# Perceiver block on one core: layer-norm statistics in TensorE column tiles, and a value stage turned by DMA

**Profile.** How to read it: one execution, slowest core, us unless ns; L and a number is a source line. 1 busy time by engine, 2 the same in 40 slices (tenths; PEclk the granted TensorE clock), 3 DMA queues, 4 the chain that set the end, 5 groups by cost and what they waited for, 6 DMA issues and landing times.

```text
span 2737.4 us, 40236 instructions
## 1 busy us (share of the span) xinstructions
PE 2551.2 (93%) x15404; PEld 1246.8 (46%) x15404; DVE 1358.8 (50%) x1532; ACT 973.1 (36%) x1206; POOL 938.0 (34%) x487
## 2 busy tenths in 40 slices
PE   4999998699999999799999989999988999999999
PEld 1333333355555444244555555554433444444444
DVE  8566667677777511567655556664125221111111
ACT  3221222466666511244355544553113321122111
POOL 5576677566666222400076023343231000000000
PEclk8999999899999999899999999999999999999999
DMA  3011111555555421011131111111110111111111
GB/s 121 25 47 49 45 36 64 139 118 118 117 120 117 85 113 54 23 44 51 44 56 46 38 36 35 34 39 41 46 46 31 54 46 54 54 46 54 54 69 61
DMA packets 208073, 169.08 MB, mean 62 GB/s; under 512 B 173312, under 2 KB 177152, under 8 KB 207888
## 3 DMA queue, kind: packets, MB, share of 16 engines
q1 hardware_dynamic: 190256, 164.99, 21.5%
q0 software_dynamic: 1088, 2.16, 0.6%
q10 hardware_dynamic: 16672, 1.12, 0.4%
HBM read 128.32 MB, written 6.36 MB: 49 GB/s over the span
## 4 chain that ended last, share of the span: by engine, by line
PE 66%; issue 14%; POOL 9%; DVE 7%; ACT 3%; DMA 1%; POOLq 0%; SPq 0%; DVEq 0%; ACTq 0%
PE ps L165 48%; PE ps L812 6%; PE ps L797 5%; POOL arena L642 4%; POOL arena L1543 2%; PE ps L1136 2%; PE ps L827 2%; PE ps L783 2%; DVE arena L338 1%; POOL wlo L151 1%; PE ps L1289 1%; DVE arena L342 1%; DVE arena L1127 1%; DVE arena L332 1%; POOL arena L637 1%
## 5 line engine op out<-in xcount | busy, mean ns | idle before, releaser
L165 PE MATMUL ps<-arena,whi 128*128 128x512 f16 x5120 | 1328.0, 382 | 77.6 <-DVE arena L342 62.7
L165 PEld LDWEIGHTS ps<-arena,whi 128*128 128x128 f16 x5120 | 496.8, 99 | 707.4 <-issue 104.5
L165 PE MATMUL ps<-arena,wlo 128*128 128x512 f16 x2560 | 767.0, 381 | 0.0
L155 DVE SCALAR_TENSOR_TENSOR wlo<-wst,whi 128x1024 f16<-128x1024 f32 x128 | 157.8, 1234 | 690.6 <-ACT whi L136 690.6
L136 ACT ACTIVATE whi<-wst 128x1024 f16<-128x1024 f32 x128 | 135.1, 1056 | 835.5 <-PE ps L165 812.9
L165 PEld LDWEIGHTS ps<-arena,wlo 128*128 128x128 f16 x2560 | 251.9, 98 | 306.9 <-issue 8.3
L642 POOL TENSOR_TENSOR arena<-arena 128x1024 f32<-128x1024 f32 x96 | 227.4, 2391 | 132.9 <-DVE arena L602 132.9
L602 DVE TENSOR_TENSOR arena<-ps,arena 128x1024 f32<-128x1024 f32 x192 | 221.4, 1216 | 90.1 <-PE ps L540 90.1
L797 PE MATMUL ps<-arena 128*128 128x512 f16 x768 | 185.3, 385 | 6.4 <-DVE consts_sb L964 4.0
L812 PE MATMUL ps<-arena 128*128 128x512 f16 x768 | 176.0, 379 | 0.5 <-DMA arena<-consts_sb 0.5
L1127 DVE SCALAR_TENSOR_TENSOR arena<-ps,vecs_sb,arena 128x960 f32<-128x960 f32 x144 | 165.3, 1148 | 12.9 <-DVE arena L1127 12.3
(11 more groups left out here) (131 smaller groups left out, 2587.4 us busy)
## 6 DMA issues: line engine op xcount, KB each, us to landing
wst<-wstream SPq DMA_DIRECT2D x160, 512.0 KB, 3.5
arena<-ctx SPq DMA_DIRECT2D x32, 512.0 KB, 4.0
arena<-abstream SPq DMA_DIRECT2D x16, 384.0 KB, 4.5
arena<-xT SPq DMA_DIRECT2D x8, 512.0 KB, 7.0
arena<-wk SPq DMA_DIRECT2D x8, 512.0 KB, 5.3
arena<-xT SPq DMA_DIRECT2D x1, 4096.0 KB, 12.6
out<-arena SPq DMA_DIRECT2D x8, 512.0 KB, 2.9
arena<-abstream SPq DMA_DIRECT2D x16, 192.0 KB, 2.4
```

The source lines that it names most:

```text
L155: e.scalar_tensor_tensor(out=wlo[:, s, :], in0=wst[:, s, :], scalar=W_SCALE, in1=whi[:, s, :], op0=ALU.mult, op1=ALU.subtract).then_inc(w_ ...
L165: mm = e.matmul(dst[:, c * HALF:(c + 1) * HALF], w, x[:, k0 + k, c * HALF:(c + 1) * HALF], start=(first and k == ks[0] and a == 0), stop=( ...
```

**Starting point.**

| what | value |
|---|---|
| time, median of 3 runs (lowest, highest) | 2745.4 us (2739.5, 2747.1) |
| profiled execution: its own time, its span | 2739.2 us, 2737.4 us |
| busy: PE, DVE, ACT, POOL | 93%, 50%, 36%, 34% |
| mean granted TensorE clock over the span | 0.976 |
| DMA over the span | mean 62 GB/s |
| value stage, one head (two "issue" pieces of the chain, 1657.31 and 1673.68 us) | 16.4 us |
| query stage, one head (226.0 us for 16) | 14.1 us |
| query norms L1289, all 16 heads, PE busy | 33.7 us |
| turn of the values L1431, 128 matmuls, PE busy | 16.6 us |
| layer-norm sums L290, 60 matmuls of 128x512 float32, PE busy | 29.4 us |
| weight DMA, 512 KB, issue to landing | 3.5 us |
| a turned-output head: DVE L1517, L1513, L1127 (3 taps) | 1.23, 1.28, 1.21 + 1.15 + 1.08 us |
| DVE product of ps and SBUF beside POOL (L602), 128x1024, mean | 1.22 us |

**Task.**

```python
def _layernorm(x, axis=-1, eps=1e-05):
    m = jnp.mean(x, axis=axis, keepdims=True)
    v = jnp.var(x, axis=axis, keepdims=True)
    return (x - m) / jnp.sqrt(v + eps)
# delta-rule attention, 16 heads of 128
q = short_conv_silu(einsum(x, Wq)); k = short_conv_silu(einsum(x, Wk)); v = short_conv_silu(einsum(x, Wv))
beta = sigmoid(einsum(x, Wb))
for t in steps:                       # 16 steps, per sequence and head; q and k l2-normed
    u = beta[t] * (v[t] - k[t] @ S);  S = S + outer(k[t], u);  o[t] = q[t] @ S
o = o * rsqrt(mean(o * o) + eps) * g_norm
y = einsum(o, Wo)
# whole block
x = x + xattn(_layernorm(x), ctx)
x = x + attn(_layernorm(x))
x = x + ffn(_layernorm(x))            # 1024 -> 2048 -> 2048 -> 1024, relu
```

**Patch.**

- Layer norm: the sums of `x` and of its square are made by TensorE for every chunk as it comes. Four float32 matmuls of 32 output columns, each over a quarter of the tokens, write four partition quarters of one bank, so that mean and variance are 128x256. Square root and reciprocal work on that; four matmuls with a picking matrix spread each row over 128 partitions and 1024 tokens. Scaled chunks stay in PSUM. The square-root table is loaded ahead.
- Beta and query norms: the same column tiles. Query norms go through HBM and come back as one 128x128 tile, turned once.
- Value stage: values and outputs are split into float16 halves in token order and turned by DMA instead of TensorE. Order of parts changed, one more step of pipeline (19 steps for 18). The factor `gno` moves into the weights of the output product; its residual is added in turned order.

```diff
+        def ln_stats(e, z, m, par):
+            first, last = isinstance(m, int) and m == 0, isinstance(m, int) and m == KC - 1
+            for b, src in ((6, x_chunk(m)), (7, lnX[par])):
...
+                for j in range(4):
+                    mm = e.matmul(bank(b)[32 * j:32 * j + 32, 0:QT], xones[:, 0:32], src[:, j * QT:(j + 1) * QT],
+                                  start=first, stop=last)
...
+        def ln_spread(e, b, src):
+            for j in range(4):
+                mm = e.matmul(bank(b, 2)[:, j * QT:(j + 1) * QT], pick[:, j * P:(j + 1) * P], src, start=True, stop=True)
+            mm.then_inc(bc_mm, 1)
...
-            e.activation(lnM, bank(4, 2), ACT.Copy).then_inc(ln_a, 1)
-            e.activation(lnV, bank(4, 2), ACT.Square).then_inc(ln_a, 1)
+            e.activation(lnm, bank(6)[:, 0:QT], ACT.Copy).then_inc(ln_a, 1)
+            e.activation(lnv, bank(6)[:, 0:QT], ACT.Square).then_inc(ln_a, 1)
...
-            e.reciprocal(lnV, lnX0).then_inc(ln_v, 1)
+            e.reciprocal(lnr, lnd).then_inc(ln_v, 1)
...
-                e.tensor_tensor(lnE[:, c % 2, :], lnT[:, c % 4, :], lnV, ALU.mult).then_inc(ln_x, 1)
+                for h in range(2):
+                    if c:
+                        e.wait_ge(ln_l, 2 * (8 * z + c - 1) + h + 1)
+                    e.tensor_tensor(bank(4 + h), lnT[:, c % 4, h * HALF:(h + 1) * HALF], bank(6 + h), ALU.mult).then_inc(ln_x, 1)
...
         def beta_pe(e):
-                    for c in range(2):
-                        mm = e.matmul(bank(4 + c)[0:H, :], w[:, k * H:(k + 1) * H], x[:, k, c * HALF:(c + 1) * HALF],
+                    for j in range(4):
+                        mm = e.matmul(bank(4)[32 * j:32 * j + H, 0:TOK // 4], w[:, k * H:(k + 1) * H],
+                                      x[:, k, j * TOK // 4:(j + 1) * TOK // 4],
...
         def prod_pe(e, h, par):
-            for g in range(G8):
-                mm = e.matmul(bank(6)[:, par * G8 + g:par * G8 + g + 1],
-                              qsq[:, g * P:(g + 1) * P], onesm[:, :], start=True, stop=True)
+            for j in range(4):
+                cols = slice(j * TOK // 4, (j + 1) * TOK // 4)
+                mm = e.matmul(bank(6)[32 * j:32 * j + 32, 0:TOK // 4], ones32, qsq[:, cols], start=True, stop=True)
...
         def dv_sp(e, u0):
+            for h in range(H + 3):
+                if has(h, 3):
+                    for k, part in enumerate((KH, KL)):
+                        e.wait_ge((ot_hi, ot_lo)[k], h - 2)
+                        e.dma_start_transpose(part[:, h - 3, :].rearrange("p (g n) -> p g n", n=P), OT[k]).then_inc(ot_dn[k], 16)
+                if 0 < h <= H:
+                    weights(u0 + 1 + h)
...
+                if has(h, 1):
+                    if h > 1:
+                        e.wait_ge(o_mm, h - 1)
+                    e.wait_ge(sv_lo, h)
+                    e.dma_start_transpose(VTB, SVB).then_inc(vt_dn, 16)
...
         def dv_pe(e):
             def step(h, par, i):
                 if has(h, 0):
-                    gemm_pe(e, "dv", h, par, xnh, xnl, parts=(0, 4))
+                    gemm_pe(e, "dv", h, par, xnh, xnl, parts=(0, 5))
...
+                    if has(h, 2):
+                        out(h)
+                    gemm_pe(e, "dv", h, par, xnh, xnl, parts=(5, 8))
...
-                    for g in range(G8):
-                        mm = e.transpose(bank(6, 2)[:, g * P:(g + 1) * P], osc[:, g * P:(g + 1) * P], xid[:, :])
-                    mm.then_inc(ot_mm, 1)
-                    for g in range(G8):
-                        mm = e.transpose(bank(4, 2)[:, g * P:(g + 1) * P], sv[1 - par][:, g * P:(g + 1) * P], xid[:, :])
-                    mm.then_inc(vt_mm, 1)
...
                 if has(h, 1):
-                    e.wait_ge(vt_lo, h)
-                    e.wait_ge(wt_lo, h)
-                    blocks(e, bank(4, 2), WT, VT, o_mm)
+                    delta(h, par)
...
         def dv_dve(e):
+                    e.wait_ge(sv_hi, h)
+                    e.tensor_tensor(SVT[1], sv[0], SVT[0], ALU.subtract).then_inc(sv_lo, 1)
                 if has(h, 2):
                     e.wait_ge(o_fc, h - 1)
-                    e.tensor_tensor(osc.rearrange("p (g d) -> p g d", g=G8), bank(4, 2).rearrange("p (g d) -> p g d", g=G8),
-                                    bc(ofac, P, 2), ALU.mult).then_inc(o_sc, 1)
+                    o = bank(4, 2).rearrange("p (g d) -> p g d", g=G8)
+                    e.tensor_tensor(o, o, bc(ofac, P, 2), ALU.mult).then_inc(o_sc, 1)
```

More of the change, by code:

```diff
@@ L211, in split_next @@
                 if what == "hi":
-                    split = split_hi_scaled if name in SCALED else split_hi
+                    split = split_hi_gno if gained else split_hi_scaled if name in SCALED else split_hi
                     split(e, u, s, (i if PER[name] == 1 else m) + (UNIT0[name] // 2 + 1))
+                elif gained:
+                    split_lo_gno(e, u, s)
                 elif name in SCALED:
@@ L270, in ln_square @@
             ln_wait_x(e, z, m)
[L271 to L274, removed]
+            if not z and m > 1:
+                e.wait_ge(st_mm, m - 1)
             e.activation(lnX[par], x_chunk(m), ACT.Square).then_inc(sq_rdy, 1)
[L277 to L280, removed]
@@ L308, in ln_act, with ln_root @@
+        def ln_root(e):
             e.activation(root, onesm[:, :], ACT.Sqrt)
+        def ln_act(e, z, between=None):
             e.wait_ge(ln_mm, 2 * z + 1)
+            e.activation(lnm, bank(6)[:, 0:QT], ACT.Copy).then_inc(ln_a, 1)
+            e.activation(lnv, bank(6)[:, 0:QT], ACT.Square).then_inc(ln_a, 1)
+            if between:
+                between()
+            e.wait_ge(ln_v, 3 * z + 2)
+            e.activation(lnd, lnv, ACT.Sqrt).then_inc(ln_a, 1)
+            e.wait_ge(bc_mm, 2 * z + 1)
@@ L329, in ln_dve @@
             e.wait_ge(ln_v, 3 * z + 1)
-            e.tensor_scalar(lnV, lnV, 0.0, LN_EPS, ALU.max, ALU.add).then_inc(ln_v, 1)
-            e.wait_ge(ln_a, 3 * z + 3)
-            e.reciprocal(lnV, lnX0).then_inc(ln_v, 1)
-            e.wait_ge(ln_v, 3 * z + 3)
+            e.tensor_scalar(lnv, lnv, 0.0, LN_EPS, ALU.max, ALU.add).then_inc(ln_v, 1)
+            e.wait_ge(ln_a, 4 * z + 3)
+            e.reciprocal(lnr, lnd).then_inc(ln_v, 1)
+            if between:
+                between()
+            e.wait_ge(bc_mm, 2 * z + 2)
@@ L412, in start_pe @@
             e.wait_ge(ones_ld, 16)
[L413 to L423, removed]
+            for c in range(KC - 1):
+                ln_stats(e, 0, c, c % 2)
+            ln_pe_end(e, 0)
             e.wait_ge(c_ld, 16 * 4)
@@ L1010, in residual_pe, with gained @@
         def residual_pe(e, name, z, sh, sl):
+            e.wait_ge(ones_ld, 32)
             def chunk(m, par, i, last):
-                if name == "do" and isinstance(m, int) and m == 0:
+                first = isinstance(m, int) and m == 0
+                if name == "do" and first:
                     return
-                gemm_pe(e, name, m, par, sh, sl, between=(lambda: ln_pe_sums(e, z)) if last and par else None)
-            pairs(e, KC, chunk, peel=1, peel_end=1)
-            ln_pe_last(e, z)
+                stats = None if first else (lambda: ln_stats(e, z, m - 1, 1 - par))
+                if name == "do" and isinstance(m, int) and m == 1:
+                    stats()
+                    do_part(e, 1, 1, 0, 8)
+                    return
+                gemm_pe(e, name, m, par, sh, sl, between=stats)
+            pairs(e, KC, chunk, peel=KC // 2)
+            ln_pe_end(e, z)
+        def gained(name, m):
+            return name == "do" and not (isinstance(m, int) and m == KC - 1)
         def residual_act(e, name, z):
             def chunk(m, par, i, last):
-                split_next(e, "hi", name, m, par, i)
+                first = name == "do" and isinstance(m, int) and m == 0
+                split_next(e, "hi", name, m, par, i, (1,) if first else (0, 1), gained(name, m))
                 ln_square(e, z, m, par)
-            pairs(e, KC, chunk)
+            pairs(e, KC, chunk, peel=1, peel_end=1)
+            ln_root(e)
             ln_act(e, z)
@@ L1026, in chunk @@
             def chunk(m, par, i, last):
-                split_next(e, "lo", name, m, par, i, (0,))
+                if not (name == "do" and isinstance(m, int) and m == 0):
+                    split_next(e, "lo", name, m, par, i, (0,), gained(name, m))
                 e.wait_ge(w_used, used(name, m))
-                e.scalar_tensor_tensor(out=x_chunk(m), in0=bank(2 * par, 2), scalar=1.0 / W_SCALE, in1=x_chunk(m),
+                x, acc = x_chunk(m), bank(2 * par, 2)
+                if name == "do":
+                    x, acc = straight(x), turned(acc)
+                e.scalar_tensor_tensor(out=x, in0=acc, scalar=1.0 / W_SCALE, in1=x,
                                        op0=ALU.mult, op1=ALU.add).then_inc(acc_rd, 1)
-                split_next(e, "lo", name, m, par, i, (1,))
```

(149 more changed lines are left out.)

225 lines of the change are left out of this document (93 added, 132 removed).

**Forecast.** TensorE was taken to bound the kernel except in the three layer norms, paced by VectorE. The terms -17 -20 -5 -8 +3 -33 sum to -80 us, giving 2665 us, between 2635 and 2715.

**After the run.** New time over old: 0.9647, so faster.

| | before | after |
|---|---|---|
| time, median | 2742.4 us (4 runs, 2735.8 to 2747.1) | 2645.0 us (4 runs, 2641.9 to 2647.4) |
| profiled execution: its own time, its span | 2739.2, 2737.4 us | 2644.4, 2642.6 us |
| busy: PE, DVE, ACT, POOL | 93%, 50%, 36%, 34% | 95%, 49%, 37%, 32% |

The ratio is 0.9647, with a 95% interval of 0.9628 to 0.9666: 97 us, or 3.5%, faster. Beside the first four experiments the kernel before took 2739.2 us, beside the last two 2735.1, so each is compared by its ratio to the kernel before that ran with it.

The account below looks back on a forecast made before the run.

Parts of the forecast that it names:

- The value stage, forecast -33 us at 14.3 us a head: Value stage: turns leave TensorE, so a head's step falls from 16.4 to 14.3 us, 33 us off in 16 heads.
- TensorE's own 13.3 us: Value stage: 10.4 us of projection and 2.9 us of block products a head, the full gain not expected.
- The first norm, forecast -17 us: First layer norm: cheaper reciprocal and chunk products, with two spreads and a low-clock product added, 17 us less.
- The two later norms, forecast -20 us: Second and third layer norms: quarter-width reciprocal and products with an operand in PSUM, 10 us less each.
- Beta, forecast -5 us: Beta's product: column tiles run beside each other, so its 10.47 us should fall to about 5 us.
- The sums inside the output products, forecast +3 us: Two output products: the norms' summing placed inside them adds about 3 us.
- The queries, forecast -8 us: Query stage: norms cost 2.1 us a head, but a following chain lets only 0.5 us a head return, 8 us.
- a factor of two: Column tiles: 0.26 us a float32 matmul at L498 against 0.49 whole-width at L290, applied to beta's product.

Follow-up runs that it names:

- the first four experiments: New layer norms alone on the kernel before, 2711.0 us; on the kernel after: values turned twice 2651.0, beta as before 2640.6, TensorE turns as idle work 2667.4 us.
- the last two: The kernel after with a multiplication for the power in the value stage, 2639.1 us; the kernel after with the ones-matrix wait later, 2641.7 us.

**Why the prediction was right, and which of its terms were mis-sized.**

The forecast was 2665 us in 2635 to 2715, as a sum of -80 us; the kernel takes 2645.0 us, 97 us less than before. Direction and range held. Several terms were off by much, their errors partly cancelled, and one step, beta's, had the mechanism wrong.

**The main cause** of the gain is the value stage: 281.6 us became 226.8. By the rows of the two profiles, 34.0 us of the 54.8 are the turns that TensorE no longer does (17.4 and 16.6 us), 15.0 us are less idle time of TensorE (21.4 us became 6.4), 3.9 us are work that moved into the product behind, and 1.9 us no row names. Of the old idle time 15.4 us were a wait for SiLU ahead of the turn of the values; all 6.4 us of the new are a wait for the output's low half. One head's step went from 16.4 to 13.7 us. With 16 TensorE turns a head put back as idle work, and all else left, the step was 14.8 us without a gap in TensorE, and 22 us of the 97 came back; with the power left out of the output's factor it was 13.04 us, also without a gap. So the turns cost 14.79 - 13.04 = 1.75 us of TensorE a head (2.1 by the busy time of their rows, which the forecast took). The rest of the 2.6 us, 0.9, is waiting that went away; no run tells whether the new order, the buffers or the longer pipeline did that. The new layer norms alone, on the kernel before, brought 30 us.

**The value stage, forecast -33 us at 14.3 us a head, was the mis-sized term.** The forecast took TensorE's own 13.3 us (13.04 measured) and added a guess of 1 us: VectorE has 11 us of work in a step, and a DMA turn lies in the chain from SiLU to the output product. The DMA turn did not hold the step: issued at 1666.2 and read at 1673.4, it had slack, and with a second one ahead of it ten steps took 137.5 us for 137.4. What holds the step is the loop from one output product over square, sum, power, scale and split to the next, and it costs 0.7 us. So the step was 0.6 us shorter than forecast, 9 us in 16 heads. The sum also counted heads in the steady state only. Outside 16 even steps the stage took 19.8 us before and 7.0 now: 3.9 us of that is the work handed on, and 8.9 us lies in the steps that fill and drain the pipeline, which the forecast put at nothing.

**The first norm, forecast -17 us,** gave 23.0, and so in every profiled run that has it: the first projection's end came at 46.8 to 47.2 us. On top of what the later norms gain come the sums. VectorE and GpSimd had finished their parts at 20.5 and 22.7 us and TensorE the last at 27.7; now TensorE, doing them all, is ready at 15.9. The 5.0 us more before the cross attention ran even are mostly the clock, and luck: the granted clock was 0.96 in the stage (0.83 before), and the next 24 matmuls took 5.3 us for 7.0. In five of the six other profiled runs with the new norm they took 7.0. The 2.6 us that the scores took longer are of the same kind: in their first 32 us the granted clock was 0.73 for 0.82, and 192 of their matmuls took 10.3 us for 7.8, but 7.8 again in the run with the second DMA turn.

**The two later norms, forecast -20 us,** gave 9.6 and 12.8: right. The reciprocal fell from 6.56 to 1.75 us, and VectorE's product from 3.18 to 1.28 us a chunk once one operand and the result lay in PSUM, with GpSimd as busy as before. The Trainium skill, in "GPSIMD Engine Reference", section 1 (Specifications), has GpSimd's SBUF interfaces shared with VectorE, with contention where a VectorE instruction has two SBUF inputs; the trace agrees, at 3.18 us against 1.28.

**Beta, forecast -5 us, gave nothing, and its part of the change cost a little.** Its product did shrink, from 10.47 to 2.80 us. But it had covered the first head's convolution, SiLU and split, and the sigmoid comes last in ScalarE's order, behind two table loads of 1.28 us each. TensorE now waits 7.9 us and comes back at half speed. From beta's start to the second keys' product the kernel before took 23.4 us, the kernel after 25.1, and the kernel after with beta alone as before 23.4 again. That last kernel took 2640.6 us for 2645.0, its ratio to the kernel before at 0.9637 for 0.9647, within the intervals of both. This step failed as a mechanism: it took the matmuls' time off without asking what ran beneath them.

**The sums inside the output products, forecast +3 us,** cost 10.3 and 8.1. In each, the sums themselves add some 4 us over what TensorE did there before. In the second, the other 3.9 is work handed on from the value stage. In the first, the other 6.2 us come from a wait that the forecast did not see: the product now starts only when the ones matrix is there, whose load is issued behind three masks. The wait is 3.4 us, and slow matmuls behind it are the rest. With that wait moved to the second chunk, this stretch took 175.1 us for 181.3; the whole, at a ratio of 0.9650 for 0.9647, did not show it.

**The queries, forecast -8 us,** gave 12.5. The step went from 13.9 to 13.4 us as forecast (the norms' PE time from 1.9 to 0.64 us a head, most of it lost again to the wait for the split products). Most of the other 4 us lies at single places where TensorE comes back from a wait at the low clock: from the fifth head's product to the sixth's 18.8 us became 14.1, and the last head's norms took 1.08 us for 3.52. No run isolates these.

That column tiles run beside each other held, and by more than was counted: beta's 96 matmuls of 256 columns, the same number of columns as the 48 of 512, took 2.80 us for 10.47, 3.7 times less. The forecast had a factor of two, read from a product in two tiles; here there are four. The Trainium skill, in "TensorEngine Tiling (Array Packing)", under Tiling Modes, Key Properties, has the tiles independent, and executing weight loads and matmuls in parallel; the trace agrees, at 3.7.

**What to carry to other kernels.**

Before counting a matmul's saved time, look at what the other engines do beneath it: TensorE work that covers a chain is worth nothing, and a gap behind it costs the clock as well. Work moved from TensorE to DMA turns paid where TensorE paced the step and the turn had a few us of slack; the step then went down to the next loop, which could be read off the waits. A fill and a drain of a pipeline belong in the sum with the steady steps. A few us in one trace can be the clock's: compare the same stretch in several runs before crediting the change.

**What the runs showed of the hardware.**

- A DMA turn of 512 KB from SBUF to SBUF landed 4.3 us after issue (a plain weight load of that size in the same stretch: 3.8), but its issue occupied the SP queue for 2.0 us where the plain load's took 0.35. The Trainium skill, in "Advanced Engine Details and Errata", X-Bar Transpose (TRN2), calls transposing DMAs as fast as regular ones; by landing that is nearly so here, by issue it is not.
- GpSimd's power on 128x8 elements took 1.64 us before and 2.50 on average after; a multiplication in its place 1.06. No run shows why the same power became slower.
- A short idle time of TensorE costs more than itself: after gaps of 4.8 and 7.9 us the next matmuls ran at half speed, which is the lower of the clock's two levels (1.2 for 2.4 GHz), for some us. Where the gap was 1.2 or 1.4 us (beta as before; the ones matrix waited for later), the same matmuls ran at full speed from the start.
